# GpSimd's six weight subtractions in a fused adapter and mixture-of-experts kernel wait for VectorE's last tile_hot

**Trace summary.** The page is one execution under the profiler, slowest core; times in us unless marked ns, Lnnn a source line. Parts: engine busy times, 40 slices in busy tenths (PEclk is TensorE's granted clock), DMA queues, the critical chain, the costliest instruction groups (busy, mean ns, idle before and its releaser), DMA issues.

```text
span 382.1 us, 7706 instructions
## 1 busy us (share of the span) xinstructions
PE 311.0 (81%) x1951; PEld 276.9 (72%) x1951; DVE 232.5 (61%) x732; ACT 144.8 (38%) x431; POOL 242.6 (63%) x266
## 2 busy tenths in 40 slices
PE   3999840553999999999999999999999999995000
PEld 1454540332999999999999999999999999993000
DVE  2159888997455555565555555556555555552595
ACT  1133321704444444444544444444444444442000
POOL 2008889975377777777777777677777777763000
PEclk9999965555899999999999999999999999998555
DMA  7964777972244455333433334333333333331998
GB/s 274 444 220 130 248 265 260 252 182 71 65 143 150 148 176 165 109 111 109 124 105 113 112 107 121 94 115 109 117 109 119 109 109 112 111 104 56 326 415 357
DMA packets 22369, 62.70 MB, mean 164 GB/s; under 512 B 5408, under 2 KB 10272, under 8 KB 22112
## 3 DMA queue, kind: packets, MB, share of 16 engines
q1 hardware_dynamic: 13216, 34.26, 26.3%
q0 software_dynamic: 9120, 28.03, 23.7%
HBM read 44.44 MB, written 17.83 MB: 163 GB/s over the span
## 4 chain that ended last, share of the span: by engine, by line
PE 74%; DVE 14%; DMA 6%; issue 2%; SPq 2%; POOL 0%; DVEq 0%; ACT 0%; POOLq 0%; ACTq 0%
PE bank L959 18%; PE bank L947 16%; PE bank L979 11%; PE bank L981 11%; PE bank L931 6%; DMA y_back<-y_rows 4%; PE bank L968 3%; PE bank L969 3%; DVE tile_hot L713 2%; PE bank L841 2%; PE bank L829 2%; SPq L337 2%; DVE row_hot L669 1%; DVE x_back L815 1%; PE bank L849 1%
## 5 line engine op out<-in xcount | busy, mean ns | idle before, releaser
L395 POOL DMA_INDIRECT y_rows<-y_sb,scatter_index x95 | 96.6, 1017 | 44.0 <-issue 30.0
L388 POOL DMA_INDIRECT h_tile<-h_rows,gather_table x95 | 92.4, 973 | 35.1 <-issue 18.3
L947 PE MATMUL bank<-w_large_up,tileT 128*128 x380 | 93.9, 329 | 0.0
L959 PE MATMUL bank<-w_high,tileT_high 128*128 x190 | 79.5, 418 | 0.0
L477 ACT ACTIVATE tileT_high<-tileT 128x256 fp32r<-128x256 f32 x95 | 39.6, 417 | 103.0 <-DVE tileT L768 103.0
L947 PEld LDWEIGHTS bank<-w_large_up,tileT 128*128 128x128 f32 x380 | 64.9, 192 | 5.2
L760 DVE TENSOR_TENSOR tileT_low<-tileT,tileT_high 128x256 fp32r<-128x256 f32 x95 | 40.4, 425 | 45.9 <-ACT tileT_high L477 45.9
L784 DVE COPY hiddenT<-bank 96x128 f32<-96x128 f32 x95 | 27.3, 287 | 60.9 <-PE bank L969 60.9
L383 POOL TENSOR_SCALAR row_hot<-iota_half,slot_row,token_value 128x128 f16<-128x128 f16 x48 | 41.8, 882 | 29.5 <-DVE slot_row L662 29.5
L501 ACT ACTIVATE y_sb<-bank,h_tile 128x256 f32<-128x256 f32 x95 | 45.0, 474 | 35.9 <-PE bank L981 35.9
L979 PE MATMUL bank<-w_large_down,hiddenT 96*128 x190 | 56.8, 379 | 0.7 <-DVE hiddenT L785 0.7
(11 more groups left out here) (125 smaller groups left out, 407.4 us busy)
## 6 DMA issues: line engine op xcount, KB each, us to landing
y_back<-y_rows SPq DMA_DIRECT2D x16, 512.0 KB, 10.1
w_large_up<-large_up SPq DMA_DIRECT2D x16, 384.0 KB, 5.3
w_small_up<-small_up SPq DMA_DIRECT2D x1, 4096.0 KB, 15.1
w_large_down<-large_down SPq DMA_DIRECT2D x1, 3072.0 KB, 16.8
h_rows<-h_sb SPq DMA_DIRECT2D x16, 160.0 KB, 1.9
xT<-x_blocks SPq DMA_DIRECT2D x4, 512.0 KB, 4.7
w_small_down<-small_down SPq DMA_DIRECT2D x16, 128.0 KB, 5.1
x_back<-x_rows SPq DMA_DIRECT2D x4, 512.0 KB, 4.5
```

The lines of the kernel that those rows point to most:

```text
L388: pool.indirect_dma_start(h_tile[:, t % H_RING, :], None, h_dram[:, :], bass.IndirectOffsetOnAxis(gather_table[:, t:t + 1].bitcast(U32), 0))\
L395: pool.indirect_dma_start(y_dram[:, :], bass.IndirectOffsetOnAxis(scatter_index[:, j:j + 1].bitcast(U32), 0), y_sb[:, j, :], None).then_in ...
L947: pe.matmul(halves[:, :, 0:INTER], tileT[:, j, c, :], w_large_up[:, bass.ds(e, 1), c, :].rearrange("p o (h i) -> p (o h) i", h=2), start=c ...
L959: last = pe.matmul(halves[:, :, INTER:HID], rows[:, j, part, :], w[:, bass.ds(chunk, 1), part, :].rearrange("p o (h i) -> p (o h) i", h=2) ...
```

**Timings so far.**

| what | value |
|---|---|
| time, median of 3 runs | 383.78 us (382.53 to 384.04) |
| the profiled execution's own time | 383.92 us |
| span of the profiled execution | 382.1 us |
| TensorE busy | 311.0 us, 81% |
| VectorE busy | 232.5 us, 61% |
| GpSimd busy | 242.6 us, 63% |
| ScalarE busy | 144.8 us, 38% |
| TensorE in the chain that ended last | 74% |
| VectorE in the chain that ended last | 14% |

**Computes.**

```
h     = x @ W.T + scaling[a] * (x @ A[a].T) @ Bm[a].T      # a: adapter of the block
logits = h @ gate_w.T
sel   = top_k(sigmoid(logits), 4);  w = softmax(logits)[sel];  w = w / sum(w)
cw_large[t, sel] += w              # 32 experts, inner width 96
cw_small[t, sel // 2] += w         # 16 chunks, inner width 128
moe(x, Wg, Wu, Wd, cw) = sum_e (silu(x @ Wg[e]) * (x @ Wu[e]) * cw[:, e]) @ Wd[e]
out   = x + moe(h, Wg, Wu, Wd, cw_large) + 0.05 * moe(h, cWg, cWu, cWd, cw_small)
```

**Change tried.** GpSimd waits, ahead of its first subtraction, until VectorE has finished all 16 `tile_hot` (`BLOCKS` is 16, and each `tile_hot` raises the semaphore by one). No instruction that computes is added, removed or given to another engine.

```diff
@@ -397,6 +397,7 @@
                     y_sb[:, j, :], None).then_inc(scattered[j], 16)
 
 
+            pool.wait_ge(tile_hots, BLOCKS)
             for c in range(POOL_SPLITS):
                 pool.wait_ge(w_high_made, c + 1)
                 pool.tensor_tensor(w_low[:, c], w_small_up[:, c], w_high[:, c].bitcast(F32), ALU.subtract)\
```

**After the run.** New time over old: 1.0042, so close to no change.

| | median | runs | lowest to highest |
|---|---|---|---|
| before | 382.83 us | 10 | 382.29 to 384.04 |
| with the wait | 384.44 us | 10 | 383.98 to 386.14 |

The ratio is 1.0042, with a 95% interval of 1.0026 to 1.0058: the kernel became slower by 1.6 us (1.0 to 2.2). The 0.42% lies inside the half per cent that the prediction called "within"; the upper end of the interval, 0.58%, does not.

A forecast was written before the change was run, and what follows sets the result against it. VectorE was taken to set the pace up to the first gather, TensorE after it. A 4.8 us tile_hot gain, a 4.0 us subtraction loss and GpSimd's later end summed to +0.2 us: 384.0 us, range 381.6 to 386.0.

The forecast's parts named there:

- within: Whole kernel: a time changed by no more than 0.5% either way, given a chance of 0.74.
- The mechanism: Ahead of the first gather: tile_hots end earlier, GpSimd's subtractions start later beside VectorE's four, and the contention only moves.
- TensorE's pace of 3.0 us for four blocks: Last eight tile_hots: with the wait they go at this pace and end near 79.9 us instead of 84.67.
- what is won there: Last eight tile_hots: a gain of 4.8 us, against a loss of 4.0 us in VectorE's own four subtractions.
- four turns of VectorE: GpSimd's six subtractions: 4 x 0.62 us added to 6 x 1.0 us, ending at 88.4 us.
- the other case: GpSimd's six subtractions: they keep 1.53 us and more each and end at up to 89.3 us.
- The sum of +0.2 us: First gather: starts at 88.5 to 89.3 us instead of 88.63, so the contention has only moved.
- the way to slower: VectorE up to the gather table: small instructions wait turns, table near 91 us, time 386.3 us; slower by over 0.5%: 0.14.

**Why the prediction was right, and which terms were off.**

**The forecast and the outcome.** The forecast was a change of +0.2 us and a time of 384.0 us, within 0.5%; measured were +1.6 us and 384.44 us. The mechanism held: VectorE's tile_hots (the one-hot columns of the gather table) come early, GpSimd's six subtractions (which make `w_low`) come late, and the contention moves. The size of the change was missed, and that the time came within 0.5 us of the forecast is in part luck: the 384.0 was built on a median of three runs, 383.78 us, and ten runs gave 382.83.

**The main cause of the outcome.** The wait moves GpSimd's six subtractions 5.3 us later, so that they end 1.6 us after the gather table is ready instead of 4.6 us ahead of it. The first gather, which GpSimd issues behind them, waits for them: it starts 0.61 us later, counted from the first tile_hot. Then the issues of the first two gathers take 1.43 and 1.27 us instead of 1.19 and 1.03, which is 0.48 us more. VectorE's next six subtractions cause it: held back until the second gather had landed, they left the two issues at 1.19 and 0.95 us. They had begun 0.40 us after the first issue and now begin 1.12 us ahead of it; why this makes them cost the issues more isn't shown. With 0.08 us of landing the second tile reaches TensorE 1.17 us later. From there TensorE is busy 97% of the time (94 to 357 us), so the delay stays. Shown by experiment: with the wait kept and one of the six subtractions taken from GpSimd, the first gather started 1.23 us earlier and the time was level with the kernel before (383.43 against 383.25 us, ratio 0.9997, interval 0.9983 to 1.0012). With a wait that is already met it was level too (383.28 us).

**Predicted: the tile_hots end near 10.0 us after the first instead of 14.8, and GpSimd starts there.** Right: 9.93, and GpSimd's start at 10.01. TensorE's pace of 3.0 us for four blocks held.

**Predicted: what is won there is lost again, since GpSimd's subtractions now meet VectorE's own.** Right. VectorE's four subtractions went from 2.48 to 6.43 us, where 6.5 was expected. The gather table came at 17.55 us after the first tile_hot, where the forecast had 17.9.

**Predicted: a GpSimd subtraction alone takes 1.0 us, and six of them with four turns of VectorE 8.5 us.** This was the term that was mis-sized: six beside four took 9.17 us. Kept apart from VectorE's, each takes 1.264 us and the six take 7.37 us instead of 6.0; VectorE's four turns then add 1.8 us, not 2.5, so part of the error cancelled. The 1.0 came from taking the pair with a tile_hot (1.53 us) as a plain sum of two turns. But alone the two take 1.22 and 0.47 us from start to start, 1.69 together, and the pair takes 0.15 us less. So here a pair's time less one partner's time gave a bound from below, not the other partner's own time. The forecast did hold the other case open (1.53 us each and a first gather at 89.3 us, 0.7 us later than before and 19.4 after the first tile_hot), and that end is where it fell: 19.36. The sum of +0.2 us took a point nearer the early end. The Trainium skill, page "GPSIMD Engine Reference", section "Elementwise — side-by-side cycle accounting", puts a two-input operation at about 2.6 cycles per element. With its clock of 1.2 GHz that makes an estimate of 1.11 us for 512 elements; the run shows 1.264.

**Left out of the prediction: the issues of the gathers.** It stopped at the start of the first gather and took the issues for unchanged. They cost 0.48 us more, nearly as much as the later start of the first gather (0.61 us).

**Predicted as the way to slower: VectorE's small instructions each wait a turn, and the table comes near 91 us.** It didn't happen: the two expert_table copies, the zero test and the table itself still follow within 0.8 us of the fourth subtraction, although GpSimd subtracts beside them. With GpSimd waiting for twelve tile_hots only, one small instruction (`past`) did take 1.24 us instead of 0.23, so it isn't impossible. The Trainium skill, page "SBUF — State Buffer", section "Who interferes with whom", says that a VectorE instruction with two SBUF inputs contends with a GpSimd instruction that reads SBUF, and that one with at most one input, outside the 2-port modes, doesn't. The trace agrees for the subtractions and tile_hots beside GpSimd's subtractions (0.68 and 0.55 us alone, 1.74 and 1.61 beside them). Whether `past`, with its one tensor input, ran in such a mode no trace shows. The trace doesn't agree for the tile_hots beside GpSimd's row_hots: the first eight ran at 0.50 us each although GpSimd made row_hots (its own one-hot rows) from SBUF all that time.

**The clock.** In the profiled execution of the changed kernel TensorE's granted clock rose from 0.50 to full (1.2 to 2.4 GHz) later than in that of before. The windows of TensorE show it (stretch in us, its length, busy and matmuls, granted clock, DMA share, GB/s), first before, then changed:

```profile
97.50:98.00 0.50, 0.50 (x4) 0.57 0.09 31
98.00:98.50 0.50, 0.50 (x6) 1.00 0.00 0
```

```profile
98.00:98.50 0.50, 0.50 (x4) 0.50 0.00 0
98.50:99.00 0.50, 0.50 (x6) 0.92 0.00 0
```

That is about 4.8 us after the second tile's transposition began in the one and 5.7 in the other, and from that transposition to the first down projection 5.73 and 6.19 us passed: 0.46 us of the two profiles' difference. No run shows it to be an effect of the change. A second kernel with the changed order of work (one semaphore more, which held nothing up) had the rise some 3.3 us after the second tile and the down projection after 5.40 us; one with the order of before (its wait already met) had some 2.9 us and 5.30. So two traces of the same order differ by 0.4 to 0.8 us, as much as the two orders do, and the four lie up to 0.9 us apart.

**What isn't settled.** The gather chain accounts for 1.17 us, and the measured change is 1.6 us with an interval that begins at 1.0. The second kernel with the changed order of work gave 1.2 us (384.41 against 383.25), and the two agree within their intervals. From the first tile_hot to the end of the span the profiles have 312.2 us for the kernel before and 311.9 us for the one with its wait already met, 314.3 us for the changed kernel and 313.4 us for its second version: 1.8 us on average, in which the clock's rise is mixed. No run isolates whether what goes beyond 1.17 us is more than scatter.

**What to carry to other kernels.**

Moving a contended piece of work out of one engine's way didn't pay here, because it met the same engine's next work, and because the engine that does it had too little idle time left ahead of its own next step. GpSimd stood idle 4.85 us before the first gather, and the wait moved its work by 5.3 us. Before such a wait is added, compare the delay with the idle time in front of the engine's next step, and don't stop the sum at that step: look at what will run beside the few instructions behind it.

**What the runs showed of the hardware.**

- A two-input subtraction of 128x512 fp32 takes 1.264 us on GpSimd alone and 0.68 us on VectorE; in a row they start 1.22 and 0.60 us apart. Side by side each pair takes 1.67 us from start to start, 0.15 less than the sum. With VectorE's tile_hot (0.55 us, 0.47 from start to start) a pair takes 1.54 us, again 0.15 less. In the steady pairs both are slowed: VectorE's instruction to 1.74 and 1.61 us, GpSimd's by 0.3 to 0.4 us. GpSimd's first of the six, which had begun 0.39 us ahead of VectorE's, wasn't slowed (1.27 us).
- VectorE's tile_hots (two inputs, fp16) weren't slowed by GpSimd's row_hots: eight took 4.02 us.
- The issue of an indirect gather on GpSimd takes 0.95 us, and the first after a pause or after the subtractions 1.19 us. Beside VectorE's two-input subtractions the first took 1.19 us in the kernel before and 1.43 in the changed one, the second 1.03 and 1.27. The third took 0.95 us in the kernel before and 1.49 in the run that kept the subtractions apart. So overlap alone doesn't set the cost, and no run shows what does.
- A semaphore that GpSimd raises by an instruction of its own, placed behind two gather issues, was raised at 86.8 us, 1.8 us before the first of them ran and before the subtraction ahead of them had begun. Such an increment doesn't tell that the work in front of it is done.
